# A gated cross-attention and expert block on one core: the front of its prologue rebuilt

## The diff under test

The affine step of the context's layernorm moves from GpSimd to VectorE, in two fused operations per tile instead of three. The context and the LayerNorm rows have separate semaphores, and the statistics no longer wait for the rows. The raw ring has eight buffers in place of four (it covers the other half of the arena too). Four rows that are needed late (`ln2_g`, `ln2_b`, `bo`, `b2`) are loaded after the weight pieces, and wo after the eighth piece in place of the twelfth. Keys and values get banks in `py`, `ph` and `pa`; the product (`K`) and the normalising of the keys (`k`) are separate events. ScalarE takes the values (`V`) and the blocks (`m`) out of psum in place of VectorE. The list's order at the front is new; `r0 r1` and `n0` stand a little earlier.

```diff
-RAW_RING = 4
+RAW_RING = 8
...
-    out = [("P", i) for i in range(4)] + [("t", i) for i in range(3)] + [("P", i) for i in range(4, 8)]
-    out += [("c", 0), ("K", 0)] + [("P", i) for i in range(8, 12)]
-    out += [("K", 1), ("V", 0), ("X", 0), ("V", 1), ("K", 2), ("V", 2)]
-    out += [("A", 0, 0), ("N", 0, 1), ("Q", 0, 1), ("B", 0, 0), ("C", 0, 0)]
+FRONT = ("P0 P1 P2 P3 t0 t1 t2 c0 K0 K1 P4 P5 P6 P7 k0 V0 X0 V1 K2 k1 P8 P9 P10 P11 A0 N1 Q1 V2 k2 B0 C0 b0 "
+         "m0 m1 D0 E0 A1 N2 W0 W1 r0 r1 W2 W3 B1 W4 W5 W6 W7 C1 F0 D1 E1 A2 N3 u0 f0 Q2 B2 C2 F1 G0 D2 E2 A3 m2 f1 Q3 B3 C3 F2 G1 "
...
-        raw = [ARENA[:, 4096 + i * 1024:5120 + i * 1024] for i in range(RAW_RING)]
+        raw = [ARENA[:, i * 1024:(i + 1) * 1024] for i in range(RAW_RING)]
...
-        def kv_at(e):
-            return KV[e] % 4 if e[0] not in ("m", "W") else KV[e] % (4 if e[0] == "W" and e[1] >= 10 else 2)
+        for name, i, bank in (("K", 0, ("py", 0)), ("K", 1, ("py", 2)), ("V", 0, ("ph", 0)), ("V", 1, ("pa", 0)),
+                              ("K", 2, ("py", 0)), ("V", 2, ("py", 2))):
+            KV_BANK.update({(name, i, h): (bank[0], bank[1] + h) for h in range(2)})
...
-            sp.wait_ge(raw_lo, Q_PIECES)
+            sp.wait_ge(raw_lo, KV_PIECES)
             sp.dma_start(wo_raw, t["L0_xattn_wo"].rearrange("(c p) n -> p c n", p=P)).then_inc(s_wo, 16)
...
-            pool.wait_ge(s_crow, 1)
-            for i in range(3):
-                pool.wait_ge(ctx_norm, i + 1)
-                ch(pool.tensor_tensor(ctx_t[i], ctx_t[i], g1r, ALU.mult))
-                ch.wait()
-                pool.tensor_tensor(ctx_t[i], ctx_t[i], b1r, ALU.add).then_inc(ctx_aff, 1)
...
+                elif name == "V":
                     for h in range(2):
                         act.wait_ge(pe_kv, KV[name, i, h] + 1)
+                        n = slice(h * 512, (h + 1) * 512)
+                        src = kv_view((name, i, h))
+                        if i < 2:
+                            act.activation(vctx[i][:, n], src, ACT.Copy, scale=QK_BACK).then_inc(v_free, 1)
...
+                elif name == "m":
+                    act.wait_ge(pe_kv, KV[name, i] + 1)
+                    act.wait_ge(s_mz, 1)
...
+                    act.activation(mT[0:HD, b, 4 * h:4 * h + 4, 0:HD], src[0:HD, :, 0:HD], ACT.Copy)
+                    act.activation(mT[HD:P, b, 4 * h:4 * h + 4, HD:P], src[HD:P, :, HD:P], ACT.Copy).then_inc(m_free, 1)
...
+            v.wait_ge(s_ln1, 32)
+            TS(b1r, b1r, XS, None, ALU.mult).then_inc(s_crow, 1)
             for i in range(3):
-                TS(ctx_t[i], ctx_t[i], mv[:, i, 0:1], stat[:, 0, i:i + 1], ALU.subtract, ALU.mult).then_inc(ctx_norm, 1)
+                ch(STT(ctx_t[i], ctx_t[i], mv[:, i, 0:1], g1r, ALU.subtract, ALU.mult))
+            v.wait_ge(s_crow, 1)
+            ch.wait()
+            for i in range(3):
+                STT(ctx_t[i], ctx_t[i], stat[:, 0, i:i + 1], b1r, ALU.mult, ALU.add).then_inc(ctx_aff, 1)
```

More of the change, by code:

```diff
@@ L80 @@
 ROUTE = (11, 17, 22, 28)
-FRONT = ("m0 m1 D0 E0 A1 N2 W0 W1 W2 W3 B1 W4 W5 W6 W7 C1 r0 r1 F0 D1 E1 A2 N3 u0 f0 Q2 B2 C2 F1 G0 D2 E2 A3 m2 f1 Q3 B3 C3 F2 G1 "
-         "D3 E3 m3 f2 w0 W8 W9 F3 G2 w1 f3 W10 W11 W12 W13 W14 W15 G3 n0 w2 w3 w4 w5 a0 r2 r3")
+FRONT = ("P0 P1 P2 P3 t0 t1 t2 c0 K0 K1 P4 P5 P6 P7 k0 V0 X0 V1 K2 k1 P8 P9 P10 P11 A0 N1 Q1 V2 k2 B0 C0 b0 "
+         "m0 m1 D0 E0 A1 N2 W0 W1 r0 r1 W2 W3 B1 W4 W5 W6 W7 C1 F0 D1 E1 A2 N3 u0 f0 Q2 B2 C2 F1 G0 D2 E2 A3 m2 f1 Q3 B3 C3 F2 G1 "
+         "D3 E3 m3 f2 w0 W8 W9 F3 G2 w1 f3 n0 W10 W11 W12 W13 W14 W15 G3 w2 w3 w4 w5 a0 r2 r3")
 def prologue_schedule():
-    out = [("P", i) for i in range(4)] + [("t", i) for i in range(3)] + [("P", i) for i in range(4, 8)]
-    out += [("c", 0), ("K", 0)] + [("P", i) for i in range(8, 12)]
-    out += [("K", 1), ("V", 0), ("X", 0), ("V", 1), ("K", 2), ("V", 2)]
-    out += [("A", 0, 0), ("N", 0, 1), ("Q", 0, 1), ("B", 0, 0), ("C", 0, 0)]
+    out = []
     for e in FRONT.split():
-        if e[0] in "mWw":
+        if e[0] in "PtcbKkXVmWw":
             out.append((e[0], int(e[1:])))
@@ L321, in walk @@
                 yield from PLAN[g][p]
-    AUX_ORDER = [e for e in PRO if e[0] in AUX] + [e for e in walk() if e[0] in AUX]
+    AUX_ORDER = [e for e in PRO if e[0] in AUX and e[0] != "k"] + [e for e in walk() if e[0] in AUX]
     U = {e: n for n, e in enumerate(AUX_ORDER)}
@@ L533, in build @@
         s_const = sem("consts_loaded")
-        s_ctx = sem("ctx_loaded")
+        s_rows = sem("rows_loaded")
+        s_ctx = [sem(f"ctx_loaded{i}") for i in range(3)]
         s_ctxz = sem("ctx_zeroed")
@@ L551, in build @@
         s_crow = sem("const_rows")
-        ctx_norm = sem("ctx_normed")
+        v_free = sem("values_out")
+        m_free = sem("products_out")
         ctx_aff = sem("ctx_affine")
@@ L670, in raw_down, with kv_list @@
             return mraw[n % 2][:, 1024:2048].rearrange("p (f n) -> p f n", f=2)
-        def kv_list():
+        def kv_list(k_at="K"):
             out = []
@@ L676, in kv_list @@
                 i = i[-1]
-                if name == "c":
-                    out += [(name, 0), (name, 1), (name, 2)]
+                if name in "Kk":
+                    name = "K" if name == k_at else ""
                 if name in ("K", "V"):
                     out += [(name, i, 0), (name, i, 1)]
-                elif name in ("t", "m", "W"):
+                elif name in ("t", "m", "W", "c"):
                     out.append((name, i))
@@ L685, in build, with kv_view @@
         KV = {e: n for n, e in enumerate(kv_list())}
-        def kv_at(e):
-            return KV[e] % 4 if e[0] not in ("m", "W") else KV[e] % (4 if e[0] == "W" and e[1] >= 10 else 2)
+        KV_BANK = {("c", 0): ("pa", 0), **{("t", i): ("py", i) for i in range(3)}, **{("m", i): ("py", i % 2) for i in range(4)},
+                   **{("W", i): ("py", i % (4 if i >= 10 else 2)) for i in range(B * CT)}}
+        for name, i, bank in (("K", 0, ("py", 0)), ("K", 1, ("py", 2)), ("V", 0, ("ph", 0)), ("V", 1, ("pa", 0)),
+                              ("K", 2, ("py", 0)), ("V", 2, ("py", 2))):
+            KV_BANK.update({(name, i, h): (bank[0], bank[1] + h) for h in range(2)})
+        def kv_view(e):
+            name, q = KV_BANK[e]
+            return {"ph": ph, "pa": pa, "py": py}[name][:, q, :]
         BEFORE, user = {}, {}
         for name, *i in PRO:
-            es = {"c": [("c", n) for n in range(3)], "K": [("K", i[0], h) for h in range(2)],
+            es = {"K": [("K", i[0], h) for h in range(2)],
                   "V": [("V", i[0], h) for h in range(2)]}.get(name, [(name, *i)])
@@ L695, in build @@
                 if e in KV or e in U:
-                    at = ("py", kv_at(e)) if e in KV else PRO_BANK[name]
+                    at = KV_BANK[e] if e in KV else PRO_BANK[name]
                     BEFORE[e] = user.get(at)
                     user[at] = e
-        KV_ACT = {e: n for n, e in enumerate(e for e in kv_list() if e[0] in ("t", "K", "W"))}
+        KD, VF, MF = ({e: n for n, e in enumerate(e for e in kv_list("k") if e[0] in names)} for names in ("tcKW", "V", "m"))
+        KV_ACT = {e: n for n, e in enumerate(e for e in kv_list("k") if e[0] in ("t", "K", "W"))}
         def row0(c, j):
@@ L732, in load_dense @@
                 else:
-                    sp.wait_ge(kv_done, KV["t", i] + 1 if i < 3 else KV["c", 2] + 1)
+                    sp.wait_ge(kv_done, KD["t", i] + 1 if i < 3 else KD["c", 0] + 1)
                 sp.dma_start(dense_view(i), dense[i][0]).then_inc(s_dn[at], 16)
@@ L752, in _ @@
             for b in range(B):
-                sp.dma_start(ctx_t[b], ctx_d[b, 0:P, :]).then_inc(s_ctx, 16)
+                sp.dma_start(ctx_t[b], ctx_d[b, 0:P, :]).then_inc(s_ctx[b], 16)
             sp.wait_ge(s_ctxz, 1)
             for b in range(B):
-                sp.dma_start(ctx_t[2][32 * b:32 * b + REST, :], ctx_d[b, P:CTX, :]).then_inc(s_ctx, 16)
+                sp.dma_start(ctx_t[2][32 * b:32 * b + REST, :], ctx_d[b, P:CTX, :]).then_inc(s_ctx[2], 16)
             rest = []
@@ L767, in _ @@
                 sp.dma_start(dst, src).then_inc(s_ln1, 16)
[L768 to L776, removed]
-            sp.wait_ge(raw_lo, Q_PIECES)
+            for i in range(K):
+                load_piece(i)
+            for dst, src in rest[6:]:
+                sp.dma_start(dst, src).then_inc(s_const, 16)
+            for i in range(K, KV_PIECES):
+                load_piece(i)
+            for j in range(4):
+                load_x(0, j)
+            for i in range(KV_PIECES, Q_PIECES):
+                load_piece(i)
+            for dst, src in rest[2:6]:
+                sp.dma_start(dst, src).then_inc(s_rows, 16)
+            sp.wait_ge(raw_lo, KV_PIECES)
             sp.dma_start(wo_raw, t["L0_xattn_wo"].rearrange("(c p) n -> p c n", p=P)).then_inc(s_wo, 16)
@@ L857, in _ @@
             first, ends = slice(4096, 5120), (slice(0, 4096), slice(5120, 8192))
```

(114 more changed lines are left out.)

## The computation

```python
# B=2, S=2048, D=512; context 2 x 154 x 512; 16 heads of 64; MLP 2048; 8 experts
def xattn(Q, K, V):                       # K = V = context
    Qn, Kn, Vn = (layernorm(a, ln1_g, ln1_b) for a in (Q, K, V))
    q, k, v = heads(Qn @ wq), heads(Kn @ wk), heads(Vn @ wv)
    attn = l2norm(q) @ l2norm(k).T        # no softmax
    x = Q + (attn @ v) @ wo + bo
    xn = layernorm(x, ln2_g, ln2_b)
    return x + gelu(xn @ w1 + b1) @ w2 + b2
x = x + tanh(g_xattn) * xattn(layernorm(x), context, context)
x = x + tanh(g_ffn) * ffn(layernorm(x))   # per batch and expert: top 256 tokens, Wg, W1, b1, W2, b2
```

## Where the time went without the edit

| what | value |
|---|---|
| median of 3 runs | 1868.13 us (1867.27 to 1868.13) |
| the profiled execution | 1868.91 us, span 1867.0 us |
| TensorE (PE) busy | 1774.1 us, 95% |
| VectorE (DVE) busy | 1260.4 us, 68% |
| ScalarE (ACT) busy | 678.4 us, 36% |
| GpSimd (POOL) busy | 424.1 us, 23% |
| chain that ended last | PE 73%, DVE 19%, ACT 3%, issue 2%, DMA 1%, POOL 1% |

### Its profile

The page is one execution under the profiler, slowest core; times in us unless marked ns, Lnnn a source line. Parts: engine busy times, 40 slices in busy tenths (PEclk is TensorE's granted clock), DMA queues, the critical chain, the costliest instruction groups (busy, mean ns, idle before and its releaser), DMA issues.

```text
span 1867.0 us, 25607 instructions
## 1 busy us (share of the span) xinstructions
PE 1774.1 (95%) x9460; PEld 872.7 (47%) x9460; DVE 1260.4 (68%) x2959; ACT 678.4 (36%) x1033; POOL 424.1 (23%) x319
## 2 busy tenths in 40 slices
PE   4777999999999999999999999999999999999997
PEld 2343444444444444444444444666665444444443
DVE  7778786876867767867888777787654454544442
ACT  3113332233222332332222255544644444444442
POOL 3213231322322313232223101212122030303021
PEclk9889999999999999999999999999999999999998
DMA  6203342332333423423322358455682454555541
GB/s 207 90 12 91 91 108 68 74 68 57 68 74 102 80 68 57 74 51 74 74 60 52 72 165 246 130 157 157 185 187 87 128 147 133 144 130 147 126 128 23
DMA packets 283993, 195.59 MB, mean 105 GB/s; under 512 B 191378, under 2 KB 238114, under 8 KB 283614
## 3 DMA queue, kind: packets, MB, share of 16 engines
q1 hardware_dynamic: 276702, 177.18, 36.2%
q0 software_dynamic: 7168, 16.78, 4.7%
HBM read 120.52 MB, written 27.26 MB: 79 GB/s over the span
## 4 chain that ended last, share of the span: by engine, by line
PE 73%; DVE 19%; ACT 3%; issue 2%; DMA 1%; POOL 1%; SPq 0%; POOLq 0%; ACTq 0%; DVEq 0%
PE ph L1773 29%; PE py L1808 29%; PE pa L1773 12%; DVE sb_hreg L1601 2%; DVE sb_nwt L1224 1%; DVE sb_wp L1366 1%; DVE sb_nwt L1222 1%; DVE sb_qreg L1262 1%; DVE sb_nwt L1226 1%; DVE sb_nwt L1253 1%; PE py L1773 1%; PE pa L1905 1%; DVE sb_wp L1360 1%; DVE sb_w L1237 1%; ACT sb_sq L1100 1%
## 5 line engine op out<-in xcount | busy, mean ns | idle before, releaser
L1808 PE MATMUL py<-sb_w,sb_hreg 128*128 128x512 f16 x2412 | 558.0, 380 | 13.2 <-DVE sb_hreg L1601 13.1
L1773 PE MATMUL ph<-sb_arena,sb_w 128*128 128x512 f16 (+1 forms) x2664 | 560.6, 361 | 1.6 <-DVE sb_wp L1713 1.6
L1601 DVE SCALAR_TENSOR_TENSOR sb_hreg<-sb_hreg 128x512 f16<-128x512 f32 (+1 forms) x304 | 218.8, 720 | 378.8 <-ACT sb_hreg L1162 377.9
L1773 PEld LDWEIGHTS ph<-sb_arena,sb_w 128*128 128x128 f16 x2664 | 259.0, 98 | 270.5 <-DVE sb_wp L1713 1.8
L1808 PEld LDWEIGHTS py<-sb_w,sb_hreg 128*128 128x128 f16 x2412 | 233.2, 98 | 289.8 <-DVE sb_hreg L1601 19.2
L1157 ACT ACTIVATE sb_hreg<-ph,sb_b1m 128x256 f32<-128x256 f32 (+1 forms) x176 | 100.4, 570 | 365.5 <-PE ph L1773 365.4
L1153 ACT ACTIVATE sb_hreg<-ph,sb_b1d 128x512 f32<-128x512 f32 x128 | 87.4, 683 | 271.8 <-PE ph L1773 271.6
L1773 PE MATMUL pa<-sb_wq_wp,sb_xT 128*128 128x512 f16 x768 | 174.8, 384 | 9.5 <-DVE sb_xT L1247 6.2
L1162 ACT ACTIVATE sb_hreg<-sb_hreg 128x512 f16<-128x512 f32 (+1 forms) x304 | 170.9, 562 | 9.7
L1007 POOL DMA_INDIRECT out_dram<-sb_arena,sb_rows_out x32 | 52.3, 1634 | 468.9 <-DVE sb_arena L1623 461.9
L1773 PE MATMUL pa<-sb_wq_wp,sb_qreg 128*128 128x512 f16 x672 | 149.6, 379 | 1.5 <-DMA sb_qreg<-sb_wp 1.2
(11 more groups left out here) (260 smaller groups left out, 1818.7 us busy)
## 6 DMA issues: line engine op xcount, KB each, us to landing
sb_wp<-in_L_ffn_W_dram SPq DMA_DIRECT2D x150, 512.0 KB, 4.5
sb_xin<-in_x_dram SPq DMA_DIRECT2D x32, 256.0 KB, 2.7
out_dram<-sb_arena SPq DMA_DIRECT2D x32, 256.0 KB, 2.2
z_scratch<-sb_z SPq DMA_DIRECT2D x29, 256.0 KB, 2.2
sb_z<-in_L_xattn_w_dram SPq DMA_DIRECT2D x12, 256.0 KB, 3.4
sb_rows<-in_L_ffn_b_dram SPq DMA_DIRECT2D x11, 256.0 KB, 5.4
sb_arena<-in_L_xattn_wk_dram SPq DMA_DIRECT2D x4, 512.0 KB, 8.4
sb_arena<-in_L_xattn_wv_dram SPq DMA_DIRECT2D x4, 512.0 KB, 4.0
```

Of the source, the lines that this page charges most:

```text
L1601: STT(hT[:, i, 1, 0:N], gf[:, i, 0:N], HS, hT[:, i, 0, 0:N], ALU.mult, ALU.subtract).then_inc(h_split, 1)
L1773: x = mm(out, lhs(a, k), rhs(b, k), start=(k == 0 and i == 0), stop=(k == n - 1 and i == 2))
L1808: x = mm(py[:, q, :], hT[:, s % 2, a, j * P:(j + 1) * P], w_of(b), start=(s == 0 and i == 0), stop=(s == FT - 1 and i == 2))
```

## Expected

TensorE waits for others in the first 75 us and is full only from about the fifth of 40 slices; query product 18 us earlier, blocks' 1 or 2 us offset by a hole: 1868.1 - 18 = 1850 us, range 1842 to 1860.

## On the chip

Faster: a run takes 1.2% less time than it did.

The kernel after takes 1844.13 us (median of 4 runs, 1843.26 to 1845.32) beside 1867.7 us of the kernel before on the same chip (4 runs, 1867.0 to 1868.13). The ratio is 0.9875, 95% interval 0.9857 to 0.9892: 23.6 us less. The profiled executions lie 25.5 us apart (spans 1867.0 and 1841.5 us): the one of before (1868.91 us) took longer than each of these four runs, and the one of after (1843.26 us) is the fastest of its four; so the traces have about 2 us more to divide than the medians.

The account below looks back on a forecast made before the run.

Parts of the forecast that it names:

- The context's step: Front: affine step on VectorE, context ready at about 14 to 17 us, first key product at about 20 instead of 29.03.
- the first four weight splits: VectorE at the front: 8.88 us beside GpSimd's affine chain, 4.62 us without it; done at about 19 us.
- Keys and values without holes: 144 matmuls after the first key product, later holes mostly close: query product at about 56 us instead of 74.24.
- The trouble that the prediction feared: Up to the first chunk: ScalarE's ordered list and key pacing lose more than the front gains, about 1873 us; slower 0.03.
- The stretch after it: Behind the query product: VectorE loses the blocks' evictions, worth 1 or 2 us, set against an equal hole.
- a hole of the same size from the new order: Stretch after the query product: a loss set against the 1 or 2 us from the blocks' evictions.
- the forecast 18: Query product at about 56 us instead of 74.24, taken as 18 us off the whole kernel.
- The rest shifts whole: Behind the front: nothing depends on absolute time, so the front's saving reaches the end nearly whole.

## Afterwards

### Why the prediction was right, and where its sum was short

**The main cause.** The kernel is 23.6 us faster (1844.13 for 1867.7 us) because the query product of the first tile starts at 54.54 us instead of 74.24, 19.7 us earlier, and the stretch from there to the first product with turned queries (queries that a DMA has transposed, in the loop behind the prologue) is 4.9 us shorter as well (132.98 us for 137.87). The 19.7 us rest on three parts: with the context's affine step alone put back on GpSimd, that product started at 63.11 us and the kernel took 1852.14 us; with the values' eviction put back on VectorE, 60.89 us and 1851.34 us; with keys and values in four banks instead of eight, 65.22 us and 1856.51 us, or 62.22 us and 1851.98 us with the first tiles' statistics moved behind the second keys. The parts overlap: their single prices at the query product, 8.6, 6.4 and 7.7 to 10.7 us, add up to more than 19.7. How much is due to each in the whole can therefore not be said, only that without any one of them the query product starts 6 to 11 us later. The new order of the list was not undone alone, so its own share stays open.

**The context's step: right.** The prediction had the context ready at 14 to 17 us, from six operations of about 0.6 us on VectorE, and the first key product at about 20 us. The six took about 0.7 us each. VectorE finished the context at 14.2 us, and the key product started at 19.44 us. It also had the first four weight splits at half their time without GpSimd beside them, 4.62 us for 8.88; it had read the 4.62 us from four other splits of the same shape (those of wq), and the first four took just that. With the affine step put back on GpSimd they took 8.88 us again; how GpSimd slows VectorE there no run shows.

**Keys and values without holes: right.** The prediction gave 34.2 us for the 144 matmuls and a query product at about 56 us. From the first key product to the query product it took 35.10 us, of which TensorE was busy for 33.92. The trouble that the prediction feared, ScalarE's ordered list holding squares and splits behind the evictions, cost TensorE little: it was idle for 1.18 of those 35.10 us, and ScalarE was busy for 12.68. With four banks and the statistics moved back, that trouble came: VectorE waited 5.97 us for squares that stood behind an eviction in ScalarE's list.

**The stretch after it: the term that was mis-sized.** The prediction set 1 or 2 us for the blocks, which VectorE no longer takes out of psum, against "a hole of the same size from the new order", so nothing. Measured is a gain of 4.9 us up to the turned queries. A loss and two gains of it were traced:

- VectorE now normalises the third keys while the query product runs and after it (56.6 to 63.6 us); in the kernel before it had done so by 70.7 us, ahead of that product. The first queries' normalising has to wait for it. The transposes of the normalised queries come 17.0 us earlier than before, not 19.7: 2.7 us lost. GpSimd works beside VectorE there, and three operations of this chain took 1.90, 0.47 and 1.19 us where the same operations elsewhere in this trace took 0.55, 0.17 and 0.17, 2.7 us more in sum; the last two ended within 0.03 us of the end of a GpSimd operation. No run parts this from the order.

```profile
54.13 1.80 POOL L1053 MEMSET sb_w<- 128x2048 f32 x1 [8.79 <-PE py L1790]
54.31 1.90 DVE L1345 TENSOR_SCALAR sb_qb_xh<-sb_xin,sb_mv,sb_stat 128x512 f32<-128x512 f32 x1
57.87 1.27 POOL L951 TENSOR_TENSOR sb_qb_xh<-sb_qb_xh,sb_rows 128x512 f32<-128x512 f32 x1
58.70 0.47 DVE L1286 TENSOR_SCALAR sb_nwt<-sb_nwt 128x16 f32<-128x16 f32 x1
59.09 1.27 POOL L955 TENSOR_TENSOR sb_qb_xh<-sb_qb_xh,sb_rows 128x512 f32<-128x512 f32 x1
59.20 1.19 DVE L1246 TENSOR_SCALAR sb_nwt<-sb_nwt 128x16 int32<-128x16 int32 x1
```

- Taking the blocks out by ScalarE is worth 2.7 us at the turned queries: with that put back on VectorE, and the raw ring at four buffers, which made no difference up to the query product, they came at 190.24 us instead of 187.52. The kernel took 1847.08 us, too near to the kernel after for the times to show it.
- The event `n0` (the normalising of the second chunk's first tile), moved ahead of the last products with wo, is worth 3.4 us there: with it alone put back the turned queries came at 190.93 us. The kernel took 1847.05 us, again too near for the times alone. In the kernel before, GpSimd's affine step ran just beside VectorE's four weight splits, the first two of which took 1.76 and 1.75 us instead of 0.68 each; the first down product waited 3.94 us and then took 5.30 us at a granted clock of 0.50 (182.4 to 187.7 us) instead of 2.75 us at 1.00. The prediction did not name this move; it stood in it only as part of the new order, from which a hole was expected. The row of GpSimd beside those splits was in the trace of the kernel before, and it was the same slowing that the prediction had counted at the front.

The three add up to 3.4 us; the other 1.5 us of the 4.9 was not traced to a part. So of the 25.5 us between the two traces, 7.5 more than the forecast 18, 1.7 came up to the query product, 4.9 in this stretch and 0.9 behind it.

**The rest shifts whole: right.** At the turned queries the trace is 24.6 us ahead, at the end 25.5 us.

### What to carry to other kernels

Ahead of a loop that fills its bounding engine, what the start saved was kept in full here (24.6 us near the loop's start, 25.5 us at the end), so read the start alone, by the times at which each product begins. In an ordered list of events ask of each psum bank who frees it and what stands ahead of that in the list of the freeing engine: with the evictions put back on the busier engine the query product started 6.4 us later here, and with half the banks 7.7 to 10.7 us later. What each would bring alone in the kernel before was not run. And look for GpSimd operations next to VectorE's operations on the chain: moving one event by seven places was worth 3.4 us in the traces.

### What the runs showed of the hardware that was not expected

The same short hole on TensorE cost a different amount from run to run, through the clock. The product of the third tile's queries starts behind a hole of 2.01 us in the kernel after and takes 5.34 us at a granted clock of 1.00. With only the event `n0` put back to its old place, which leaves the list up to that point as it is, the hole is 2.01 us again, but the product takes 7.03 us at a granted clock of 0.76, with 0.50 from 95.1 to 97.1 us. With the context's affine step put back on GpSimd it is 2.02 us, 7.03 us and 0.76; with the values' eviction put back on VectorE 2.01 us, 5.34 us and 1.00. In the other three runs with a part undone it is 2.01 or 2.02 us and 7.03 us. In these traces the granted clock behind a hole of that length thus can't be told from its length, and one stage time read from one trace can carry 1.7 us of it. In these runs it went no further: the transposes of this tile's normalised queries, which wait for VectorE, start 58.5 us behind the first query product in the kernel after, with `n0` put back and with the context's step put back alike.

The weight splits, which have two tiles as input, are not the only operations of VectorE that took longer beside GpSimd: the step that makes a tile's residual, a tensor-scalar operation with one tile as input, took 1.49 us beside GpSimd in the kernel after (at 147.34 us), and 0.54 us where GpSimd was idle when it began (at 41.11 us). A tensor-scalar operation on only 16 elements per partition took 1.19 us beside GpSimd (at 59.20 us) instead of 0.17 (at 45.88 us).
